# A router that reads raw rows through centred weights, inside the stage ahead of it

## What was changed

The router weights are centred once (the mean over the 256 features is taken off each of the 8 columns), so that raw rows give the logits but for rstd, and rstd multiplies them when all are there. The raw rows are turned without a normalise pass. The centred weights are the stationary operand (128 x 8) and the turned rows the moving one (2 matmuls of 512 columns for a batch, into 8 partitions); ScalarE copies the 8 x 512 logits out, TensorE turns them back in 4 small transposes, and ScalarE copies 128 x 32 to SBUF. Router 0 does this for batch 0 and the turning of batch 1 around the last batch of attention, and the rest behind it. Router 1 does six of its batches in the slots of the last batch of the state-space block, the seventh behind the last scan, the eighth behind the last output product. For this the rows of batches 0 to 3 are loaded back from DRAM early, in the last batch: two loads of 512 KB ahead of the C row of group 1, two ahead of that of group 5. The rest of the diff renames or merges semaphores.

```diff
+FEED_ORDER = (tuple(range(BATCH)), (4, 5, 0, 1, 2, 3, 6, 7))
+FEED_PAIR = ([((0, 4), (5, 1), (2, 3))[i % 3] for i in range(BATCH)], [(0, 1)] * 6 + [(2, 3), (6, 7)])
+FEED_AT = (2, 10, 18, 26, 34, 42)
+IN_LAST = len(FEED_AT)
...
+        halves = [[w.rearrange("p c d -> p (c d)")[:, i * KD * SEQ:(i + 1) * KD * SEQ].rearrange("p (k t) -> p k t", k=KD)
+                   for i in range(2)] for w in (m_wt[0], m_dbt[0])]
+        late = m_xt[0].rearrange("p k t -> p (k t)"), m_wt[1].rearrange("p c d -> p (c d)")
+        staged = [w[:, i * CPB * D:(i + 1) * CPB * D].rearrange("p (c d) -> p c d", c=CPB)
+                  for w in (m_dt[0].rearrange("p k t -> p (k t)"), u_raw[0]) for i in range(2)]
+        x_turned = ([f_xt[i % 2] for i in range(BATCH)], [halves[i // IN_LAST][i % 2] for i in range(BATCH)])
+        lg_turned = ([f_flat[i % 2][0:E, 0:SEQ] for i in range(BATCH)],
+                     [late[i // IN_LAST][0:E, (i % 2) * SEQ:(i % 2 + 1) * SEQ] for i in range(BATCH)])
+        lg_raw = (r_pm, m_bc[:, 0:NCH * E])
...
+                    if b == BATCH - 1 and n in (1, 5):
+                        if n == 1:
+                            sp.wait_ge(S("f1_rows"), 16 * RING)
+                            sp.wait_ge(S("m_exp"), SLOTS * (BATCH - 1))
+                        else:
+                            sp.wait_ge(S("m_y0"), KI * (BATCH - 1))
+                        for k in range(n // 2, n // 2 + 2):
+                            sp.dma_start(staged[k], xs[1][k * SEQ:(k + 1) * SEQ].rearrange("(c p) d -> p c d", p=P))\
+                                .then_inc(S("ld_back"), 16)
                     sp.dma_start(m_c[i % RC], c_rows[b % 2][n].partition_broadcast(P)).then_inc(S(f"m_cl{i % RC}"), 16)
-            sp.wait_ge(S("m_y"), KI * BATCH)
-            sp.wait_ge(S("f1_rows"), 16 * (BATCH - 1))
-            sp.dma_start(x[:, RING * CPB:, :], xs[1][0:RING * SEQ].rearrange("(c p) d -> p c d", p=P))\
-                .then_inc(S("ld_back"), 16)
...
             attention(BATCH - 1, True, False)
+
+
+            def x_copy(r, i, k):
+
+                if k == 0:
+                    if r == 0 and i == 0:
+                        a.wait_ge(S("a_bias"), BATCH)
+                    a.wait_ge(S("f_tr"), BATCH * r + i + 1)
+                    if i >= 2:
+                        a.wait_ge(S("f_lgmm"), BATCH * r + i - 1)
+                copy = a.activation(x_turned[r][i][:, k, :], ps[FEED_PAIR[r][i][k]][:, :], ACT.Copy)
+                if k == KD - 1:
+                    copy.then_inc(S("f_xt"), 1)
+
+            def lg_copy(r, i):
+                a.wait_ge(S("f_lgmm"), BATCH * r + i + 1)
+                if i >= 2:
+                    a.wait_ge(S("f_small"), BATCH * r + i - 1)
+                a.activation(lg_turned[r][i], ps[FEED_PAIR[r][i][0]][0:E, :], ACT.Copy).then_inc(S("f_lgc"), 1)
+
+            def raw_copy(r, i):
+
+                if r and i == 0:
+                    a.wait_ge(S("m_cst"), 16 * BATCH)
+                a.wait_ge(S("f_small"), BATCH * r + i + 1)
+                b = FEED_ORDER[r][i]
+                at = E * (place(b) if r else CPB * b)
+                a.activation(lg_raw[r][:, at:at + CPB * E], ps[FEED_PAIR[r][i][1]][:, 0:CPB * E], ACT.Copy)\
+                    .then_inc(S("f_raw"), 1)
+
+            for k in range(KD):
+                x_copy(0, 0, k)
+            lg_copy(0, 0)
+            raw_copy(0, 0)
             o_copy(BATCH - 1)
+            for k in range(KD):
+                x_copy(0, 1, k)
+            for i in range(2, BATCH + 2):
+                if i < BATCH:
+                    for k in range(KD):
+                        x_copy(0, i, k)
+                if i - 1 < BATCH:
+                    lg_copy(0, i - 1)
+                if i - 2 >= 1:
+                    raw_copy(0, i - 2)
 
 
             def tap_copy(k):
...
             def feed(r):
-                for b in range(BATCH):
-                    a.wait_ge(S("f_tr"), BATCH * r + b + 1)
-                    if b >= 2:
-                        a.wait_ge(S("f_lgmm"), BATCH * r + b - 1)
-                    for k in range(KD):
-                        last = a.activation(f_xt[b % 2][:, k, :], ps[2 * (b % 2) + k][:, :], ACT.Copy)
-                    last.then_inc(S("f_xt"), 1)
-                a.wait_ge(S("f_lg"), r + 1)
+                a.wait_ge(S("f_lg"), 2 * r + 1)
                 a.activation(r_ex, r_lg, ACT.Exp).then_inc(S("f_ex"), 1)
                 if r == 0:
...
                         m_pre(b + 1, q)
+                    else:
+                        for i in range(IN_LAST):
+                            for k in range(KD):
+                                if q == FEED_AT[i] + 1 + k:
+                                    x_copy(1, i, k)
+                            if q == FEED_AT[i] + 4:
+                                lg_copy(1, i)
+                            if q == FEED_AT[i] + 6:
+                                raw_copy(1, i)
                     if q in ZTH_AT:
                         m_zevac(b, ZTH_AT.index(q))
+            for i in range(IN_LAST, BATCH):
+                for k in range(KD):
+                    x_copy(1, i, k)
+                lg_copy(1, i)
+                raw_copy(1, i)
             feed(1)
 
 
...
             with v.Fori(1, BATCH - 1) as b:
                 attention(b, True, True)
             attention(BATCH - 1, True, False)
+
+            v.wait_ge(S("by_ones"), 1)
+            v.scalar_tensor_tensor(out=wr[:, :, :], in0=ps[0][:, 0:E].unsqueeze(1).to_broadcast([P, KD, E]), scalar=-1.0 / D,
+                                   in1=wr[:, :, :], op0=ALU.mult, op1=ALU.add).then_inc(S("weights"), 1)
             a_normalise(BATCH - 1)
             a_update(BATCH - 1)
 
...
                 v.wait_ge(S(updated), n_updated)
                 layer_norm_scales()
-                for b in range(BATCH):
-                    if b >= 2:
-                        v.wait_ge(S("f_tr"), BATCH * r + b - 1)
-                    if r and b == RING:
-                        v.wait_ge(S("ld_back"), 16)
-                    for c in range(CPB):
-                        last = ln_apply(f_xn[b % 2][:, c, :], CPB * b + c)
-                    last.then_inc(S("f_xn"), 1)
                 ce = "p (c e) -> p c e"
                 lg, eq, ex, oh, pm, cmp_ = [q.rearrange(ce, e=E) for q in (r_lg, r_eq, r_ex, r_oh, r_pm, r_cmp)]
                 ec = "p (e c) -> p e c"
                 tot, cum = r_tot.rearrange(ec, e=E), r_cum.rearrange(ec, e=E)
                 v.wait_ge(S("ld_r"), 16 * 3)
-                v.wait_ge(S("f_lgmm"), BATCH * r + BATCH)
-                v_log = ps[7][:, 0:NCH * E].rearrange(ce, e=E)
-                link(v.tensor_tensor(lg, v_log, br[:, :].unsqueeze(1).to_broadcast([P, NCH, E]), ALU.add))
+                v.wait_ge(S("f_raw"), BATCH * r + BATCH)
+                link(v.tensor_tensor(lg, lg_raw[r].rearrange(ce, e=E), rstd.unsqueeze(2).to_broadcast([P, NCH, E]), ALU.mult))
+                link(v.tensor_tensor(lg, lg, br[:, :].unsqueeze(1).to_broadcast([P, NCH, E]), ALU.add))
                 link(v.tensor_reduce(r_mx, lg, AX.X, ALU.max))
                 top = r_mx.unsqueeze(2).to_broadcast([P, NCH, E])
...
+
+            def x_turn(r, i):
+
+                b = FEED_ORDER[r][i]
+                if r == 0:
+                    t.wait_ge(S("a_xadd"), b + 1)
+                    if i >= 3:
+                        t.wait_ge(S("f_raw"), i - 2)
+                else:
+                    if b < RING:
+                        t.wait_ge(S("ld_back"), 16 * (b + 1) if b % 2 else 16 * (b + 2))
+                    else:
+                        t.wait_ge(S("m_xupd"), 2 * (b + 1))
+                    if i == 0:
+                        t.wait_ge(S("m_wt"), KI * BATCH)
+                        t.wait_ge(S("m_sz"), KI * (BATCH - 1))
+                    elif i < IN_LAST:
+                        t.wait_ge(S("f_raw"), BATCH + i)
+                    else:
+                        t.wait_ge(S("m_scan"), SLOTS * BATCH)
+                for k in range(KD):
+                    for c in range(CPB):
+                        rows = staged[b][:, c, :] if r and b < RING else x[:, (kept(b) if r else CPB * b) + c, :]
+                        last = turned(ps[FEED_PAIR[r][i][k]][:, c * P:(c + 1) * P], rows, k, c)
+                last.then_inc(S("f_tr"), 1)
+
+            def logits(r, i):
+                t.wait_ge(S("f_xt"), BATCH * r + i + 1)
+                for k in range(KD):
+                    last = t.matmul(ps[FEED_PAIR[r][i][0]][0:E, :], wr[:, k, :], x_turned[r][i][:, k, :],
+                                    start=(k == 0), stop=(k == KD - 1))
+                last.then_inc(S("f_lgmm"), 1)
+
+            def lg_turn(r, i):
+                t.wait_ge(S("f_lgc"), BATCH * r + i + 1)
+                for c in range(CPB):
+                    last = t.transpose(ps[FEED_PAIR[r][i][1]][:, c * E:(c + 1) * E], lg_turned[r][i][:, c * P:(c + 1) * P],
```

(85 more changed lines are left out.)

## The computation

```python
def _layernorm(x, axis=-1, eps=1e-05):
    m = jnp.mean(x, axis=axis, keepdims=True)
    v = jnp.var(x, axis=axis, keepdims=True)
    return (x - m) / jnp.sqrt(v + eps)
...
def _L0_ffn_ref(x, Wr, br, W1, b1, W2, b2):
    tokens = x.reshape(-1, d)
    logits = tokens @ Wr + br
    probs = jax.nn.softmax(logits, axis=-1)
    expert = jnp.argmax(probs, axis=-1)
    max_prob = jnp.take_along_axis(probs, expert[:, None], axis=-1)
    ...
    return (out * max_prob).reshape(x.shape)
x = x + _L0_attn_a_ref(_layernorm(x, axis=-1), ...)
x = x + _L0_ffn_ref(_layernorm(x, axis=-1), ...)
x = x + _L0_attn_b_ref(_layernorm(x, axis=-1), ...)
x = x + _L0_ffn_ref(_layernorm(x, axis=-1), ...)
```

## Baseline

| | |
|---|---|
| median of 3 runs | 1615.09 us |
| the profiled execution's own time, its span | 1617.17 us, 1615.4 us |
| busy share: PE, DVE, ACT, POOL | 86%, 66%, 59%, 57% |
| last attention output product ends, expert choice of router 0 starts | 209.2 us, 252.2 us |
| last output product of the state-space block ends, expert choice of router 1 starts | 1368.6 us, 1417.0 us |
| granted TensorE clock in 174 to 194, 218 to 252, 1376 to 1417 us | 1.00, 0.60, 0.50 |
| PE busy share in 218 to 252 us | 34.00 of 34.00 us |
| ACT copy of 128x512 from PSUM to SBUF in the routers (L521) | 596 ns |
| ACT decay and input operations of a slot (L630, L640) | 716 ns, 710 ns |
| POOL product of a group of four slots (L423) | 4726 ns |
| DMA of a row of C to all partitions (L355), median | 3.9 us |

### One profiled run, no edit

The page is one execution under the profiler, slowest core; times in us unless marked ns, Lnnn a source line. Parts: engine busy times, 40 slices in busy tenths (PEclk is TensorE's granted clock), DMA queues, the critical chain, the costliest instruction groups (busy, mean ns, idle before and its releaser), DMA issues.

```text
span 1615.4 us, 22069 instructions
## 1 busy us (share of the span) xinstructions
PE 1385.1 (86%) x6934; PEld 979.2 (61%) x6934; DVE 1063.7 (66%) x1625; ACT 952.1 (59%) x1749; POOL 916.6 (57%) x417
## 2 busy tenths in 40 slices
PE   2899878799997998989989899999997652949997
PEld 1566576799843555555655556555565541938997
DVE  5566546233341798999899998899989983362332
ACT  1222121343324899998998989989899870203442
POOL 1111000455300799889989899898998984004552
PEclk9999968899998999999999999999998685568999
DMA  9100021667430494894958949579496793316663
GB/s 301 50 26 26 27 78 52 206 207 211 117 104 14 100 225 107 194 206 110 223 131 196 221 111 222 139 175 217 101 225 156 161 222 104 126 40 193 207 208 95
DMA packets 98196, 235.66 MB, mean 146 GB/s; under 512 B 10601, under 2 KB 41454, under 8 KB 85552
## 3 DMA queue, kind: packets, MB, share of 16 engines
q0 software_dynamic: 21376, 119.30, 33.8%
q1 hardware_dynamic: 72496, 111.42, 22.7%
q10 hardware_dynamic: 4224, 3.67, 0.7%
HBM read 116.65 MB, written 18.88 MB: 84 GB/s over the span
## 4 chain that ended last, share of the span: by engine, by line
PE 62%; ACT 11%; DVE 11%; issue 8%; POOL 4%; DMA 2%; SPq 1%; ACTq 1%; POOLq 0%; DVEq 0%
PE ps L1110 11%; PE ps L1334 10%; PE ps L1265 9%; PE ps L1274 8%; ACT arena L630 4%; ACT arena L640 4%; PE ps L1363 4%; DVE arena L1058 4%; PE ps L1135 3%; PE ps L1303 3%; POOL arena L423 2%; PE ps L1405 2%; PE ps L1172 2%; PE ps L1126 2%; PE ps L1208 2%
## 5 line engine op out<-in xcount | busy, mean ns | idle before, releaser
L1110 PEld LDWEIGHTS ps<-cst,arena 128*128 128x128 f32 x2524 | 330.8, 152 | 364.0 <-issue 234.2
L423 POOL TENSOR_TENSOR arena<-arena 128x2048 f32<-128x2048 f32 x98 | 463.0, 4726 | 117.9 <-DVE arena L1058 87.9
L1110 PE MATMUL ps<-cst,arena 128*128 128x128 f32 x2524 | 410.2, 293 | 119.4 <-ACT arena L640 49.3
L1058 DVE TENSOR_TENSOR_SCAN arena<-arena,ps 128x512 f32<-128x512 f32 x392 | 471.3, 1212 | 61.7 <-PE ps L1110 53.1
L630 ACT ACTIVATE arena<-arena,a_neg 128x512 f32<-128x512 f32 x512 | 366.5, 716 | 51.6 <-DVE arena L1058 38.7
L640 ACT ACTIVATE arena<-arena,m_bt 128x512 f32<-128x512 f32 x512 | 363.4, 710 | 0.9 <-PE ps L1110 0.9
L1334 PE MATMUL ps<-arena,tapw 128*128 128x512 f32 x512 | 261.0, 609 | 0.0
L392 POOL DMA_INDIRECT arena<-rows,arena x78 | 76.0, 974 | 246.0 <-DVE arena L912 222.5
L932 DVE TENSOR_TENSOR arena<-ps,arena 128x256 f32<-128x256 f32 x78 | 33.2, 425 | 204.0 <-PE ps L1274 141.8
L1265 PEld LDWEIGHTS ps<-arena 128*128 128x128 f32 x1248 | 155.6, 197 | 3.8
L1058 DVE TENSOR_TENSOR_SCAN x<-arena,ps 128x512 f32<-128x512 f32 x120 | 143.8, 1211 | 19.7 <-PE ps L1110 17.8
(11 more groups left out here) (150 smaller groups left out, 1628.5 us busy)
## 6 DMA issues: line engine op xcount, KB each, us to landing
arena<-in_W SPq DMA_DIRECT2D x94, 512.0 KB, 8.9
arena<-arena POOLq DMA_DIRECT2D x45, 1024.0 KB, 8.7
arena<-c_rows SPq DMA_DIRECT2D x128, 256.0 KB, 3.9
x<-arena POOLq DMA_DIRECT2D x29, 1024.0 KB, 8.8
arena<-x POOLq DMA_DIRECT2D x15, 1024.0 KB, 8.9
rows<-x SPq DMA_DIRECT2D x16, 512.0 KB, 3.4
x<-x POOLq DMA_DIRECT2D x7, 1024.0 KB, 9.2
x<-residual SPq DMA_DIRECT2D x12, 512.0 KB, 5.5
```

The source lines that it names most:

```text
L423: g.tensor_tensor(h, h, m_c[i % RC].unsqueeze(1).to_broadcast([P, KI, SEQ]), ALU.mult)\
L1058: v.tensor_tensor_scan(out=h[:, k, :], data0=m_a[g % RA], data1=ps[SCAN_BANK[g % 3]][:, :], initial=0.0, op0=ALU.mult, op1=ALU.add).then_i ...
L1110: return t.transpose(bank, src[:, k * P:(k + 1) * P], ident)
```

## Expected

Both routers stand alone between two stages, where TensorE bounds the kernel with transposes and logits. Terms: -40 (router 1) - 12 (router 0) + 1 (multiplies) + 10 (last batch) = -41 us, giving 1574 us, range 1562 to 1588.

## Timing with the edit

Change in run time: -3.1%.

The changed kernel takes 1565.55 us (median of 4 runs, 1564.68 to 1567.65) against 1615.3 us (median of 4, 1612.84 to 1617.27): 49.7 us less, a ratio of 0.9689 with a 95% interval of 0.9674 to 0.9704. The profiled execution took 1567.65 us with a span of 1565.9 us.

What follows compares the result with a forecast made beforehand.

Steps and rivals of the forecast that it cites:

- Second router: Router 1, behind the state-space block: only one batch stays behind the output product, about 8.5 us; saves 40 us.
- First router: Router 0, behind attention: six batches still come behind it, about 28 us with the rest; saves 12 us.
- its price for the logits: Router 0: logits shrink from 3.21 to about 1.7 + 0.9 us a batch at the low clock.
- Given back in the last batch of the state-space block: Fuller ScalarE (11 us more) and early loads ahead of C rows; delays overlap and partly hide, charged 10 us.
- Multiply by rstd: Two multiplies by rstd, given back at 1 us.
- The strongest case for a slower kernel: Early loads and fuller ScalarE queue stall the last batch's six insertions, 8 to 10 us each: 1620 us; slower: 0.02.

## Review

### Why the prediction was right, and where it was off

The forecast was 1574 us, in 1562 to 1588 us; the kernel went from 1615.3 to 1565.55 us. The main cause is the second router, the one behind the state-space block. It used to stand alone between the output product and the choice of experts, 48.4 us with TensorE busy for 40 of them, and now it stands there for 6.4 us, because seven of its eight batches are done earlier. With all eight put behind the output product, in the new form, the kernel took 1588.55 us and the router 29.0 us; the same edit with the early loads in another queue cost 22.6 us. So of 42 us, 22.5 come from where the work stands and 19.5 from how it is done.

**Second router, forecast -40 us, measured -42.0.** The forecast set 8.5 us behind the output product, with the transposes priced at the low clock; the terms that it lists add up to 7.4 us and a small copy. Six batches in the slots and one behind the last scan went off the path as it said. The remainder was 6.4 us: the granted clock was at its full level there (1.00), eight transposes took 1.09 us and not 1.8, the turning back 0.41 and not 1.2. VectorE's chain of statistics and rstd then ended last, 0.18 us behind ScalarE's last copy. The forecast had that chain beside the others, not as the limit.

**First router, forecast -12 us, measured -17.0.** This is the step that failed, in size, and its price for the logits was wrong in two ways. It held that a batch would still cost 1.8 us of transposes and about 2.6 us of logits at the low clock, 1.7 of them for the wide matmuls. No run shows 1.7 us: the wide matmuls of a batch took 1.88 us at the full clock, and 3.58 us in a stretch of the last state-space batch with a granted clock of 0.54 (1322 to 1327 us):

```profile
1322.88 3.58 PE L1295 MATMUL ps<-arena,wr 128*8 128x512 f32 x4 [1.17 <-ACT arena L538]
```

With that, the 1.8 us for the transposes and 0.42 us for the small ones, a batch at the low clock would take 5.8 us and not 4.4, more than the 5.0 us before. By this estimate six batches would have taken 8 us more than forecast and left 4 us of the gain of 12. But the clock wasn't low: 1.00 granted and 3.7 us for a batch, where the kernel before had 0.60 and 5.0 us. That the term erred by 5 us only, and on the safe side, is luck: one error hid the other. With the turned rows made stationary again, all else left in place, the granted clock fell to 0.58 and a batch went back to 5.0 us, the router from 24.0 to 29.9 us, and the kernel took 1571.84 us. So about 6 us of the first router's gain are the form of the logits and the clock that came with it. At the full clock the two forms cost TensorE nearly the same: 1.85 us for the narrow matmuls of a batch (the first of router 0 in that run, at 212.55 us), 1.88 us for the wide ones, with 0.41 us for the small transposes on top. Adding up the time of operations at one clock would have found no gain in the weights being held. The other 13.0 us by which the router became shorter come from the lead of 8.7 us (rstd and normalising ahead of the first transpose) and the two batches turned earlier; attention ended 2.0 us later, where 3 were forecast, which leaves 17.0.

The busy share did not tell the clock: with narrow matmuls TensorE was busy 30.00 of 30 us and granted 0.58, with wide ones 22.46 of 25 us and granted 1.00. The Trainium skill, in "TensorE: Matmul & The Clock Gate", Part 1, ties the two levels of the clock to how busy TensorE has been lately. Taken by the busy share of the profile, this rule would have kept the clock up in the narrow form; the measurement decides, and it was down.

**Given back in the last batch of the state-space block, forecast 10 us, measured 10.7.** The size was right and half of the reason was wrong, so the size is partly luck. The forecast charged both ScalarE's 11 us of added copies, in a stretch where it was busy 19.05 of 20 us, and the early loads that stand ahead of rows of C in SyncE's queue. The added work cost next to nothing of this: with the loads where the change put them the stretch on GpSimd was 106.5 us without it and 106.55 with it, and with the loads in the other queue 99.15 and 99.7 us. ScalarE's busy share of 95% was no proof that more work there would tell: GpSimd ended the stage, and its backlog hid a delay of 2.65 us of the scans (the start of the last two, 1307.41 against 1310.06 us). The cost came from the early loads. One row of C right behind the second pair of 512 KB loads took 16.11 us from issue to landing, with GpSimd idle for 10.42 us. With the loads issued by ScalarE the same row took 9.2 us and its wait fell to 2.46 us, the next row's was 0.76 us, the stretch fell to 99.7 us and the kernel to 1557.96 us, 7.6 us less. Of the 3.9 us that remained above the kernel before, 3.3 were there without the work in the slots too, as waits for these two rows, which took 9.5 and 10.20 us where they took 3.6 and 3.9 us before. So the loads make the rows late in either queue. How they do it in the other queue stays open: the DMA share was 1.02 and 1.03 around these rows without them and 1.03 and 1.05 with them, and no run took the 2 MB away or spread them out.

The Trainium skill, in "DMA: Bandwidth & Descriptors", section "Issuing engines are not separate DMA queues", says that DMAs run on the same 16 engines whoever issues them, and that issuing from several only saves the issue time. The rows' late landing with the loads in either queue agrees with the first half. The measurement differs from the second: issuing from ScalarE saved 7.6 us, far more than the 1 us that the issue of two loads takes, since a small load that GpSimd waits for no longer stood behind 1 MB. The same page, "Queues, rings and completion order", gives SyncE and ScalarE a row of rings each, and has every DMA engine switch between the rows packet by packet. With that the trace agrees: 16.11 us for the row behind the loads, 9.2 us for it beside them.

**Multiply by rstd, forecast 1 us, measured 0.9.** One operation of 0.42 us with its gap in each router.

The four terms measured give -42.0 - 17.0 + 10.7 + 0.9 = -47.4 us, and 2.3 us of the measured 49.7 are in none of them. The traces have such amounts in stretches that the change doesn't touch: from the first convolution of the state-space block to GpSimd's last batch the lead grows from 15.2 to 17.6 us, and the kernel that differs only in who issues the loads reached GpSimd's first product of the state-space block 2.5 us sooner (513.39 against 515.89 us), with the same code up to there. This is left as the spread between executions.

The strongest case for a slower kernel, stalls of 8 to 10 us at each of six insertions, did not come: the insertions cost about 0.55 us together, and the loads stalled GpSimd once, for 10.42 us.

### What to carry to other kernels

Find the stretch in which a stage stands alone with one engine busy, and move its batches into the stage ahead as their inputs come ready: 22.5 us came from that, at half a microsecond of cost in a stage whose end another engine sets. The loads that such a move brings forward belong to its price: they cost 10.7 us here, and 3.3 us from the other queue. Ask for every load that is moved early what stands behind it in its queue; a row that an engine waits for should not stand behind 1 MB of loads that are not urgent. Where the profile names what ended a wait, compare it with the landings too: a wait of 2.77 us put down to a scan ended 0.14 us after a load had landed. When a matmul's operands can be swapped, look at the granted clock of the stretch and not only at the number of operations.

### What was unexpected of the hardware

- The form of the logits alone switched the granted clock of a stretch between its two levels: 128x8 matmuls with the rows stationary gave 0.58 with TensorE busy all the time, 128x512 ones with 8 columns held gave 1.00 with TensorE busy 90% of it, both between the same transposes. The wide form is no guarantee: for one batch of router 1 in the slots the granted clock was 0.54, and it took 3.58 us and not 1.88.
- A 256 KB broadcast load took 16.11 us behind two 512 KB loads of the same queue, and 9.2 and 9.5 us with these in another queue; without them it took 3.6 us, at a DMA share of 1.02.
